# Expert slots of two units with 512 columns, V masks of the last units on ScalarE, and new step orders, in a decoder layer on eight cores

## The chip, the cores and the metric

The kernel runs on the eight NeuronCores of one Trainium2 chip; cores 0 to 3 lie on one die, 4 to 7 on the other. Every core computes 8 of the 64 sequences with the same program and the same weights, and the cores exchange nothing. The time is that of the slowest core in microseconds of device time. Before the change it is 226.67 us (median of 2 runs, 226.45 to 226.88).

## The reference

The layer computes, for 64 sequences of 128 positions and 128 features in float32:

```
local  = chunk_attention(x, windows of 16)                 # 16 heads of 8, self attention
atrous = the same on x taken every third position
x1 = layernorm(x + (local + atrous) @ Wo.T + bo)
x2 = layernorm(x1 + softmax((x1 Wxq + b)(ctx Wxk + b).T / sqrt(128)) (ctx Wxv + b))   # 77 context positions
cw = softmax(x2 w_router) * softmax(x2 w_gating / 0.1);  cw = cw / (sum(cw) + 1e-9)    # 8 experts
y  = sum over e of cw[e] * ((silu(x2 w_gate[e]) * (x2 w_up[e])) @ w_down[e])           # 128 -> 512 -> 128
out = layernorm(x2 + y)
```

All 8 experts are computed for each position; the router only weighs them.

## The kernel before, in words

A core works on four *units* of two sequences (256 positions). Each unit goes through attention (self and cross) and then through the experts. Two sets of attention buffers alternate (`k = u % 2`), with two PSUM banks each, `pair[k]` (A and B). The experts have three PSUM banks `ring[0..2]` for gate and up, and `y_ps` for down.

No scheduler decides the order. `ORDER` holds for each engine a list of steps, written out; `plan` turns it into calls. `q:2` is step `q` of unit 2; `gate`, `up`, `down`, `silu`, `h`, `high`, `low`, `y` and `add` are steps of the experts and are counted in order. Every engine goes through its list strictly in order and waits on semaphores: a step whose operand is late holds up all that stand behind it.

Attention steps of a unit, with their engines: `q`, `k`, `vs` (projections on TensorE, evicted by ScalarE or VectorE); `qe0`, `qe1` (GpSimd spreads Q by heads); `sc0`, `sc1`, `scl` (scores, TensorE), `sm*` (maximum and subtraction, VectorE), `e*` (exponential, ScalarE); `rs`, `nm0` (sums and product, VectorE), `nm1` and `pz` (product and zeroes, GpSimd), `tr0`, `tr1` (transposes, VectorE); `v0` to `v4` (V with the rows of each window and a mask by heads); `av0`, `av1` (P*V, TensorE), `oc*` (eviction), `wo` (output projection, then residual and statistics on VectorE), `pow1` (GpSimd), `ln1` (ScalarE); then cross attention `x1t`, `qx`, `sx`, `ex`, `pt`, `ax`, `pow2`, `ln2`; `x2t` (transpose of x2), `th` and `tl` (its split, below), `rt` and `cw` (router). For units 2 and 3, V goes out to memory and comes back spread (`vo`, `vi`, 18 transfers, SyncE), and the steps `v0` to `v4` mask it in place on VectorE (line 837).

The experts work in fp32r with split operands: x = high + low. One product is three matmuls (`three`, lines 555 to 557): high by high, low by high, high by low. ScalarE rounds the high part of a weight (`piece`, line 743), GpSimd subtracts it (`piece`, line 1049); for the hidden tiles the same is done by `high` (line 757) and `low` (line 1056). One expert step covers 256 of the 512 hidden columns for the 256 positions of one unit, as two halves side by side in one bank:

```
for i in range(PAIR):
    ins = three(ring[(2 * at + up) % 3][:, i * TOKU:(i + 1) * TOKU], (e, int(up)),
                (n % FC * PAIR + i) * P, x2H[:, f, :], x2L[:, f, :], True, True)
```

So each of `gate`, `up` and `down` is 6 matmuls of 256 columns; an expert of a unit has 2 such steps. ScalarE then takes `silu` of the gate, VectorE multiplies by up (`h`, line 944), `high` and `low` split it, `down` accumulates both steps in `y_ps`. VectorE multiplies the result by the router's weight (`y`, line 956; the weight is loaded from memory by SyncE, step `share`), GpSimd sums (`add`, line 1063). `gate` n waits for `h` n-2, `up` n for `silu` n-1, `silu` n for `down` n-4, and the first `down` of an expert for the `y` before. After a unit's eight experts come `yt` (transpose), `r3` (residual, statistics), `pow3`, `fin` and `store`. Units follow one another: all experts of unit 0, then of unit 1, and so on, while the attention of the next units runs between their steps.

`fill` steps are matmuls of 512 columns on a tile of zeroes (line 625), put where TensorE would have nothing to do in the start.

Of the kernel before, what the change touches and what calls it, by code (L numbers as in the profile page):

```python
# [17 lines left out]
ALU = mybir.AluOpType  # L18
ACT = mybir.ActivationFunctionType
F32 = mybir.dt.float32  # L20
# [22 lines left out]
NCW = 4  # L43
# [20 lines left out]
        "sc1:2 scl:2 sx:1 down down gate pt:1 up down down gate up ax:1 gate up gate up down gate up down x2t:1 gate "  # L64
        "up gate up down down gate rt:1 q:3 up gate up down k:3 av0:2 av1:2 vs:3 gate up down gate wo:2 kv:3 up down "
        "down gate up gate up gate x1t:2 sc0:3 qx:2 down down sx:2 up gate up down down gate up down gate down up "
        "sc1:3 scl:3 yt pt:2 gate up gate ax:2 down down up gate up gate down down up gate up x2t:2 down gate up rt:2 "
        "down gate up gate down down up gate up gate up down gate down up av0:3 av1:3 down gate wo:3 down up gate up "
        "gate up down x1t:3 down gate up down down gate up gate up yt qx:3 gate sx:3 down up down gate pt:3 down down "
        "up gate up gate ax:3 up gate down down up gate up down down gate up x2t:3 gate up gate down down up gate up "  # L70
        "rt:3 down down gate up gate up gate down up gate down up gate up down down gate up yt gate up down down gate "
        "up down down gate up down gate up down gate up gate down up down gate up gate up gate down up gate down up "
        "down down down down yb yt"
    ),
    "ACT": (
        "q:0 vh:0 q:1 k:1 vh:1 e0:0 e1:0 el:0 piece piece piece piece piece piece piece piece piece kv:0 piece piece "
        "oc0:0 oc1:0 e0:1 e1:1 piece el:1 piece ln1:0 x1t:0 piece qx:0 piece ex:0 piece pt:0 kv:1 oc0:1 oc1:1 ln2:0 "
        "x2t:0 th:0 piece cw:0 q:2 silu silu piece vh:2 piece ln1:1 high high kv:2 silu piece x1t:1 silu high high "
        "qx:1 e0:2 e1:2 ex:1 el:2 silu pt:1 silu high high silu silu high high ln2:1 silu silu high x2t:1 th:1 silu "
        "silu piece cw:1 q:3 high piece high piece silu oc0:2 piece vh:3 high high silu silu silu ln1:2 high high "  # L80
        "high kv:3 x1t:2 qx:2 silu silu high high silu silu ex:2 silu high pt:2 high high silu silu high ln2:2 silu "
        "silu high high silu x2t:2 high high silu e0:3 e1:3 el:3 silu high silu high high silu silu silu th:2 cw:2 "
        "fin oc0:3 high high high silu silu high ln1:3 high silu silu high high silu x1t:3 high qx:3 silu ex:3 high "
        "silu silu high silu pt:3 high high silu high silu silu high ln2:3 silu high high fin silu x2t:3 th:3 silu "
        "high silu high cw:3 silu high silu high silu silu high high silu high silu high silu high high silu high "
        "silu silu high silu high fin high silu silu high silu high high silu high silu high fin"
    ),
# [1031 lines left out]
```

## Time and profile before

| what | value |
|---|---|
| median of two runs | 226.67 us |
| the profiled execution | 226.57 us |
| its span, slowest core (6) | 224.8 us |
| spans of the eight cores | 221.7 to 224.8 us |
| TensorE busy in it | 210.1 us |
| GpSimd busy | 182.5 us |
| VectorE, ScalarE busy | 147.6 us, 145.0 us |
| first expert matmul, core 6 | 49.42 us |

The span runs from the first to the last instruction of a core; the time contains what lies around it. "Busy" is the union of the durations of an engine's instructions. Matmuls overlap, so the pace of a run of them is read from their starts, not from their durations. In the timeline a row is a start, a duration, an engine, a line of the kernel, an operation, the tile written and the tiles read, and in brackets how long the engine had been idle and what ended it.

### The profile page before, as it was taken

The numbers are of one execution on the slowest core, as the hardware profiler recorded it, in microseconds if no ns is written. First come the engines' busy times: TensorE is split into PE (matmuls) and PEld (weight loads), VectorE is DVE, ScalarE is ACT, GpSimd is POOL, SyncE is SP. The second block draws the span as 40 slices with busy tenths as digits, with TensorE's granted clock in tenths as the row PEclk, the third lists the DMA queues.
The fourth block names the chain that finished last, engine by engine and source line by source line (L and its number), as shares of the span: only waits on it lengthen the run. The fifth ranks groups of instructions, "written<-read, shape, count | busy, mean of one in ns | idle before, by whom it ended". The sixth has DMA issues, their size and how long they took to land.

```text
span 224.8 us, 4998 instructions; the slowest of 8 cores (221.7 to 224.8 us)
## 1 busy us (share of the span) xinstructions
PE 210.1 (93%) x1818; PEld 200.3 (89%) x1818; DVE 147.6 (66%) x351; ACT 145.0 (65%) x292; POOL 182.5 (81%) x181
## 2 busy tenths in 40 slices
PE   8699688879999999999999999999999999999990
PEld 6489685769999999999999999999999999999980
DVE  0669989649589699834599989745464463734332
ACT  3349375579977589275856968866766884455620
POOL 2889959999999939999767998895696856889871
PEclk9979699999999999999999999999999999999998
DMA  6999910020433600422442010230110005112000
GB/s 169 257 347 327 324 42 1 0 60 1 79 97 104 134 0 1 74 65 81 127 86 38 11 24 0 41 76 29 26 25 26 0 3 102 40 50 50 0 0 23
DMA packets 13400, 16.53 MB, mean 74 GB/s; under 512 B 1696, under 2 KB 12096, under 8 KB 13376
## 3 DMA queue, kind: packets, MB, share of 16 engines
q1 hardware_dynamic: 12704, 15.00, 25.2%
q0 software_dynamic: 144, 0.59, 1.2%
q10 hardware_dynamic: 528, 0.63, 0.9%
q8 instruction: 14, 0.23, 0.4%
q14 instruction: 10, 0.08, 0.1%
HBM read 15.36 MB, written 0.85 MB: 72 GB/s over the span
## 4 chain that ended last, share of the span: by engine, by line
PE 79%; DVE 12%; ACT 3%; POOL 3%; issue 2%; POOLq 0%; DVEq 0%; ACTq 0%
PE ring L555 13%; PE ring L556 12%; PE ring L557 12%; PE y_ps L555 7%; PE y_ps L557 6%; PE y_ps L556 6%; PE pair L513 5%; PE pair L423 3%; DVE Vst L837 2%; DVE wide L876 2%; POOL wide L1024 2%; PE y_ps L625 2%; DVE sh L944 1%; PE ring L423 1%; PE pair L530 1%
## 5 line engine op out<-in xcount | busy, mean ns | idle before, releaser
L1056 POOL TENSOR_TENSOR hL<-sh,hH 128x512 fp32r<-128x512 f32 x64 | 82.8, 1308 | 15.5 <-ACT hH L757 15.2
L555 PE MATMUL ring<-x2H,wH 128*128 128x256 f32 x256 | 74.3, 290 | 0.2 <-DVE sh L944 0.2
L556 PE MATMUL ring<-x2L,wH 128*128 128x256 f32 x256 | 72.4, 283 | 0.0
L557 PE MATMUL ring<-x2H,wL 128*128 128x256 f32 x256 | 72.3, 283 | 0.0
L944 DVE TENSOR_TENSOR sh<-sh,ring 128x512 f32<-128x512 f32 x64 | 43.5, 683 | 31.5 <-PE ring L557 21.3
L751 ACT ACTIVATE sh<-ring 128x512 f32<-128x512 f32 x64 | 38.0, 596 | 34.7 <-PE y_ps L557 17.1
L555 PEld LDWEIGHTS ring<-x2H,wH 128*128 128x128 f32 x256 | 48.9, 191 | 1.1 <-issue 0.5
L556 PEld LDWEIGHTS ring<-x2L,wH 128*128 128x128 f32 x256 | 49.0, 191 | 0.1
L557 PEld LDWEIGHTS ring<-x2H,wL 128*128 128x128 f32 x256 | 48.9, 191 | 0.0
L757 ACT CAST hH<-sh 128x512 fp32r<-128x512 f32 x64 | 38.5, 617 | 9.3 <-DVE sh L944 9.0
L555 PE MATMUL y_ps<-hH,wH 128*128 128x256 f32 x128 | 37.9, 296 | 0.5 <-DVE yexp L956 0.5
L556 PE MATMUL y_ps<-hL,wH 128*128 128x256 f32 x128 | 36.2, 283 | 0.0
L557 PE MATMUL y_ps<-hH,wL 128*128 128x256 f32 x128 | 36.2, 282 | 0.0
L1049 POOL TENSOR_TENSOR wL<-wraw,wH 128x512 fp32r<-128x512 f32 x24 | 31.7, 1339 | 3.7 <-ACT wH L743 3.5
L555 PEld LDWEIGHTS y_ps<-hH,wH 128*128 128x128 f32 x128 | 24.4, 191 | 1.1 <-DVE yexp L956 0.7
L556 PEld LDWEIGHTS y_ps<-hL,wH 128*128 128x128 f32 x128 | 24.4, 191 | 0.0
L557 PEld LDWEIGHTS y_ps<-hH,wL 128*128 128x128 f32 x128 | 24.4, 191 | 0.0
L1063 POOL TENSOR_TENSOR ysum<-ysum,yexp 128x256 f32<-128x256 f32 x27 | 20.9, 774 | 3.5 <-DVE yexp L956 2.3
L1024 POOL TENSOR_TENSOR wide<-score,pa 128x1152 f32<-128x1152 f32 x8 | 17.3, 2181 | 4.7 <-ACT score L666 4.7
L956 DVE TENSOR_TENSOR yexp<-y_ps,cwb 128x256 f32<-128x256 f32 x28 | 11.8, 420 | 10.5 <-PE y_ps L557 9.7
L513 PE MATMUL pair<-wide,Vst 128*128 128x128 f32 x112 | 15.9, 298 | 1.8 <-DVE wide L876 1.8
L513 PEld LDWEIGHTS pair<-wide,Vst 128*128 128x128 f32 x112 | 14.6, 209 | 2.4 <-DVE wide L876 2.2
(150 smaller groups left out, 338.2 us busy)
## 6 DMA issues: line engine op xcount, KB each, us to landing
wraw<-weights SPq DMA_DIRECT2D x8, 768.0 KB, 17.0
cwb<-cwd SPq DMA_DIRECT2D x32, 128.0 KB, 3.7
Vst<-vd SPq DMA_DIRECT2D x36, 64.0 KB
selR<-sel POOLq DMA_DIRECT2D x1, 576.0 KB, 8.8
xrow<-x_in SPq DMA_DIRECT2D x4, 128.0 KB, 7.0
pb<-packB ACTq DMA_DIRECT2D x1, 392.0 KB, 4.9
xT<-xT_in SPq DMA_DIRECT2D x3, 128.0 KB, 4.3
out<-ysum SPq DMA_DIRECT2D x3, 128.0 KB, 2.1
```

The lines of the kernel that those rows point to most:

```text
L513: mm(dst, Vst[k][:, U * j + b, :], Pt[k][:, b, j].rearrange("p s x k -> p x s k"), start=j == 0, stop=False)
L555: mm(dst, wH[(slice(None), *w)][:, a:a + P], rh, start=start, stop=False)
L556: mm(dst, wH[(slice(None), *w)][:, a:a + P], rl, start=False, stop=False)
L557: return mm(dst, wL[(slice(None), *w)][:, a:a + P], rh, start=False, stop=stop)
L751: sc.activation(sh[:, n % 4, :], ring[2 * at % 3][:, :], ACT.Silu).then_inc(silu_ready, 1)
L757: sc.copy(hH[:, n % 4, :], sh[:, n % 4, :]).then_inc(hH_ready, 1)
L944: ve.tensor_tensor(sh[:, n % 4, :], sh[:, n % 4, :], ring[(2 * at + 1) % 3][:, :], ALU.mult)\
L956: ve.tensor_tensor(yexp[:, n % 2] if n else ysum[:, f % 2], y_ps[:, 0:TOKU].rearrange("p (b t) -> p b t", b=U), cwb[:, at % NCW, :, :], AL ...
L1024: po.tensor_tensor(Qbd[k][:, b], Qr[k][:, b].rearrange("p j (s k) -> p (j s) k", s=WIN) .unsqueeze(2).broadcast_to([P, n, QUAD, CHUNK]), h ...
L1049: po.tensor_tensor(wL[:, n // 3, n % 3, :], wraw[:, n // 3, n % 3, :], wH[:, n // 3, n % 3, :].bitcast(F32), ALU.subtract).then_inc(piece_ ...
L1056: po.tensor_tensor(hL[:, n % 4, :], sh[:, n % 4, :], hH[:, n % 4, :].bitcast(F32), ALU.subtract)\
L1063: po.tensor_tensor(ysum[:, f % 2], ysum[:, f % 2], yexp[:, e % 2], ALU.add).then_inc(sum_done, 1)
```

## The change

1. **Slots.** The experts no longer follow unit by unit. A list of 20 slots sets what is worked on: unit 0 alone with experts 0 to 3; units 0 and 1 together with experts 4 to 7; units 1 and 2 with 0 to 3; units 2 and 3 with 4 to 7; unit 3 alone with 0 to 3. A slot of two units has 4 steps instead of 2, each with one 128-column piece of the weights for 512 positions. `y`, `add` and `share` go by slots (20, 18 and 20 instead of 32, 27 and 32 instructions; those of two units are twice as wide, and four adds are written as two instructions or one by the buffers). Three sum buffers stand for two, eight router buffers for four; to make room `selR` and `idle` lie in the router buffers' place.
2. **Masks.** Step `vm` on ScalarE masks V of units 2 and 3 in four activations each; VectorE's `v0` to `v4` of these units are gone.
3. **Small steps.** The negated mean is made by VectorE (in `stats`) instead of GpSimd; the router's weights take 8 operations with 5 waits between them instead of 9 with 8; `th` reads PSUM directly, and the full copy of x2's transpose follows after `tl`.
4. **Orders.** All five lists are new.

```diff
+ALONE = 4
+def slots(units, experts):
+    first, rest = range(ALONE), range(ALONE, experts)
+    out = [((0,), e) for e in first]
+    for f in range(units - 1):
+        out += [((f, f + 1), e) for e in (first if f % 2 else rest)]
+    return out + [((units - 1,), e) for e in (rest if units % 2 else first)]
...
+        def ffn_weights(t, c):
+            us, e = SLOTS[t]
+            if len(us) == 2:
+                return [(slice(0, U * TOKU), c * P)]
+            return [(slice(i * TOKU, (i + 1) * TOKU), (c * PAIR + i) * P) for i in range(PAIR)]
...
-                    for i in range(PAIR):
-                        ins = three(ring[(2 * at + up) % 3][:, i * TOKU:(i + 1) * TOKU], (e, int(up)),
-                                    (n % FC * PAIR + i) * P, x2H[:, f, :], x2L[:, f, :], True, True)
+                    for cut, w in ffn_weights(t, c):
+                        ins = three(ring[(2 * at + up) % 3][:, cut], (e, int(up)), w,
+                                    x2H[:, toks, :].rearrange("p u t -> p (u t)"), x2L[:, toks, :].rearrange("p u t -> p (u t)"), True, True)
...
+                        for v in us:
+                            if t == FIRST[v] and c == 0:
+                                pe.wait_ge(x2L_ready[v % SETS], v // SETS + 1)
...
+                elif name == "vm":
+                    act.wait_ge(v_landed[k], 16 * NBLK * WIN * g)
+                    own = Vst[k][:, :, :].rearrange("p n (x y d) -> p (n x) y d", x=QUAD, y=QUAD)
+                    for y in range(QUAD):
+                        ins = sc.activation(own[:, :, y, :], own[:, :, y, :], ACT.Copy, scale=rowy[:, y:y + 1])
+                    ins.then_inc(vst_ready[k], NVR)
...
-                return ve.tensor_scalar(var, m[:, :, 1], EPS, None, ALU.add)
+                ve.tensor_scalar(var, m[:, :, 1], EPS, None, ALU.add).then_inc(var_sem, 1)
+                ve.tensor_scalar(shift_, m[:, :, 0], -1.0, None, ALU.mult).then_inc(mean_sem, 1)
...
-                    sc.copy(x2H[:, u, :].rearrange("p (b t) -> p b t", b=U), x2T[k])\
+                    sc.copy(x2H[:, u, :].rearrange("p (b t) -> p b t", b=U), two(A, P))\
```

Of the new lists one line is shown, TensorE's from unit 0's end on: `rt:0 q:2 k:2 gate up vs:2 gate up gate x1t:1 up gate qx:1 up sx:1 kv:2 sc0:2 sc1:2 pt:1 gate scl:2 ax:1 down down up gate up gate x2t:1 down down rt:1 q:3 up gate up gate k:3`.

VectorE between the split of x2 of unit 0 (`x2L`) and the first product of the experts (`sh`), before; `lmax0` and `lg0` are the router's logits of unit 0, `keys1` the residual of unit 1:

```order
L890 TENSOR_TENSOR keys1<-pair1,xrow1 128x256
L802 BN_STATS bst1<-keys1 128x6 x2
L804 MEMSET pause 128x1
L806 BN_AGGR mv1<-bst1 128x2 x2
L808 TENSOR_SCALAR vareps1<-mv1 128x2
L919 TENSOR_TENSOR x2L<-pair0,x2H 128x256
L913 TENSOR_REDUCE lmax0<-pair0 128x4
L914 TENSOR_TENSOR lg0<-pair0,lmax0 128x32
L818 TENSOR_SCALAR keys0<-pair0,pa,bkq 128x288 x4
```

and now:

```order
L1024 TENSOR_TENSOR x2L<-pair0,x2H 128x256
L993 TENSOR_TENSOR keys1<-pair1,xrow1 128x256
L904 BN_STATS bst1<-keys1 128x6 x2
L906 MEMSET pause 128x1
L908 BN_AGGR mv1<-bst1 128x2 x2
L910 TENSOR_SCALAR vareps1<-mv1 128x2
L911 TENSOR_SCALAR shift1<-mv1 128x2
L1018 TENSOR_REDUCE lmax0<-pair0 128x4
L1019 TENSOR_TENSOR lg0<-pair0,lmax0 128x32
```

Unit 1's residual and statistics, with one row more, have moved from ahead of the split to between the split and the router's logits.

ScalarE around the masks of unit 2 (`Vst0`), now; `lg1` is unit 1's router, `hH` the high part of a hidden tile, `sh` the silu, `KxT1` and `Vx1` keys and values of unit 3:

```order
L840 ACTIVATE lg1<-lg1 128x2x8
L769 ACTIVATE Vst0<-Vst0,pa 128x72x8 x4
L787 COPY x2<-pair1 128x256
L859 CAST hH<-sh 128x512
L853 ACT_TABLE_LOAD
L853 ACTIVATE sh<-ring1 128x512
L859 CAST hH<-sh 128x512
L790 ACTIVATE KxT1<-pair1,pa 128x154
```

Before, no row on `Vst0` stood in this list: it had after `lg1` three rows that evict unit 3's Q, and then `hH` and weight pieces in turn. Four activations now stand ahead of the next `hH`.

TensorE where the first slot of two units begins, now; `ring<-x2H,wH` and the two rows behind it are the three matmuls of one product:

```order
L626 MATMUL ring<-x2H,wH 128x256
L627 MATMUL ring<-x2L,wH 128x256
L628 MATMUL ring<-x2H,wL 128x256
L626 MATMUL ring<-x2H,wH 128x512
L627 MATMUL ring<-x2L,wH 128x512
L628 MATMUL ring<-x2H,wL 128x512
L505 MATMUL pair<-xT,pa 128x288
```

The last three rows of 256 columns end `up` 7; the three of 512 are all of `gate` 8, which was six rows of 256 before; `k` of unit 3 follows.

## Rows read from the trace of the kernel before

**Rows 1.** Page: busy us (share of the span) and instructions of each engine.
```profile
PE 210.1 (93%) x1818; PEld 200.3 (89%) x1818; DVE 147.6 (66%) x351; ACT 145.0 (65%) x292; POOL 182.5 (81%) x181
```

**Rows 2.** Windows: stretch, its length, busy us per engine (instructions), TensorE clock, DMA, GB/s.
```profile
20.00:40.00 20.00, 16.60 (x146) 14.30 (x142) 17.84 (x31) 11.80 (x31) 16.88 (x16) 0.91 0.42 145
...
60.00:80.00 20.00, 19.79 (x171) 19.27 (x167) 16.90 (x36) 13.87 (x26) 19.01 (x18) 1.00 0.42 107
```

**Rows 3.** Timeline of TensorE, its last steps ahead of the experts and the first gate.
```profile
49.15 0.65 PE L441 MATMUL pair<-xT,pa 128*128 128x288 f32 x2
49.42 0.50 PE L555 MATMUL ring<-x2H,wH 128*128 128x256 f32 x1
```

**Rows 4.** Chain of waits in order of time: start, us, engine, tile, line.
```profile
204.94 0.23 PE y_ps L555
...
218.29 0.22 PE pair L600 x2
...
220.73 0.20 POOL shift L1006
```

**Rows 5.** Groups of instructions by line, TensorE, whole span: count, busy us, mean ns.
```profile
L555 PE MATMUL ring<-x2H,wH 128*128 128x256 f32 x256 | 74.3, 290 | 0.2 <-DVE sh L944 0.2
L555 PE MATMUL y_ps<-hH,wH 128*128 128x256 f32 x128 | 37.9, 296 | 0.5 <-DVE yexp L956 0.5
```

**Rows 6.** Timeline of TensorE inside a run of expert matmuls.
```profile
200.46 0.28 PE L555 MATMUL ring<-x2H,wH 128*128 128x256 f32 x1
200.58 0.28 PE L556 MATMUL ring<-x2L,wH 128*128 128x256 f32 x1
```

**Rows 7.** Cores: span and mean granted clock.
```profile
core 2: 221.7 us, clock 0.994
core 6: 224.8 us, clock 0.980
```

**Rows 8.** Window of core 6 at the lower clock (columns as in rows 2).
```profile
25.00:28.00 3.00, 3.00 (x15) 3.00 (x16) 2.92 (x5) 0.00 (x0) 3.00 (x4) 0.50 0.92 323
```

**Rows 9.** Timeline of TensorE in narrow windows: starts of two fills, three matmuls apart.
```profile
34.35 0.63 PE L625 MATMUL ring<-idle 128*128 128x512 f32 x2
...
35.05 0.63 PE L625 MATMUL ring<-idle 128*128 128x512 f32 x2
```

**Rows 10.** Timeline of TensorE: an f32 matmul's first record, and both records.
```profile
154.90 0.38 PE L530 MATMUL pair<-keys,pb 128*128 128x256 f32 x1
154.90 0.60 PE L530 MATMUL pair<-keys,pb 128*128 128x256 f32 x2
```

**Rows 11.** Timeline of VectorE: around the first gate, and unit 1's split.
```profile
46.56 0.42 DVE L890 TENSOR_TENSOR keys<-pair,xrow 128x256 f32<-128x256 f32 x1 [2.27 <-PE pair L523]
47.82 0.17 DVE L808 TENSOR_SCALAR vareps<-mv 128x2 f32<-128x2 f32 x1
48.64 0.19 DVE L914 TENSOR_TENSOR lg<-pair,lmax 128x32 f32<-128x32 f32 x1
76.77 0.42 DVE L919 TENSOR_TENSOR x2L<-pair,x2H 128x256 fp32r<-128x256 f32 x1 [0.32 <-ACT x2H L731]
```

**Rows 12.** Groups by line, VectorE: masks of units 2 and 3, product `h`.
```profile
L837 DVE TENSOR_TENSOR Vst<-Vst,pa 128x512 f32<-128x512 f32 x8 | 6.3, 814 | 0.0
L944 DVE TENSOR_TENSOR sh<-sh,ring 128x512 f32<-128x512 f32 x64 | 43.5, 683 | 31.5 <-PE ring L557 21.3 <-ACT sh L751 9.4 <-DVE keys L860 0.2
```

**Rows 13.** Groups by line, ScalarE and GpSimd: high parts, table loads, low parts.
```profile
L757 ACT CAST hH<-sh 128x512 fp32r<-128x512 f32 x64 | 38.5, 617 | 9.3 <-DVE sh L944 9.0
L751 ACT ACT_TABLE_LOAD x8 | 10.3, 1283 | 0.1
L1056 POOL TENSOR_TENSOR hL<-sh,hH 128x512 fp32r<-128x512 f32 x64 | 82.8, 1308 | 15.5 <-ACT hH L757 15.2
```

**Rows 14.** Chain of waits: last scores of unit 2. Timeline of SyncE's queue: scatter of V.
```profile
58.94 1.67 PE pair L423 x40
...
58.32 11.65 SPq L362 DMA_DIRECT2D Vst<-vd  x18
```

More of the change, by code:

```diff
@@ L78 @@
[L78 to L86, printed above, removed]
[4 rows of a table added]
+        "oc0:2 piece piece piece silu high silu ln1:2 x1t:2 high qx:2 silu ex:2 high high e0:3 e1:3 el:3 silu silu "
@@ L87 @@
+        "silu high high silu silu high silu high silu high high silu high silu fin high fin fin"
     ),
     "DVE": (
[6 rows of a table removed]
-        "fin"
[6 rows of a table added]
     ),
     "POOL": (
-        "qe0:0 qe1:0 qe0:1 qe1:1 pz:0 xb:0 piece piece nm1:0 piece piece piece piece pz:1 piece pow1:0 piece piece "
-        "nm1:1 x1b:0 xb:1 piece piece piece pow2:0 piece piece piece piece qe0:2 pow1:1 qe1:2 x1b:1 low low low piece "
-        "piece low pz:2 nm1:2 xb:2 low low pow2:1 piece add low low piece low piece piece add piece low piece add low "
@@ L131, in plan @@
         else:
-            f, n = divmod(n, PER_UNIT.get(name, 16))
-            steps.append(("ffn", units - 1 if (engine, name) in ONLY_LAST else f, (name, n)))
-    return steps
+            steps.append(("ffn", 0, (name, n)))
+    return steps
+def slots(units, experts):
[4 more added lines that the diff above has]
+    return out + [((units - 1,), e) for e in (rest if units % 2 else first)]
 def rows_of(j):
@@ L167, in build_decoder @@
     FC = F // P // PAIR
-    NCH = E * FC
+    SLOTS = slots(UNITS, E)
+    STEPS = [(t, c) for t, (us, e) in enumerate(SLOTS) for c in range(FC * len(us))]
+    FIRST = [min(t for t, (us, e) in enumerate(SLOTS) if u in us) for u in range(UNITS)]
+    FINAL = [max(t for t, (us, e) in enumerate(SLOTS) if u in us) for u in range(UNITS)]
+    HOLD = 3
     TOKU = U * P
@@ L194, in build_decoder @@
         bias_ps = ring[1]
+        rest_banks = (y_ps, ring[0])
         h_at = -(-nc.sbuf_base // 32) * 32
@@ new lines, in ffn_step @@
+                    before = [v for v in range(n) if cwb_span(v) & cwb_span(n)]
+                    if before:
+                        sp.wait_ge(y_taken, before[-1] + 1)
+                    at = cwb_at_slot(n)
+                    sp.dma_start(cwb[:, at:at + len(us), :, :].rearrange("p s b t -> p s (b t)"),
+                                 cwd[us[0]:us[-1] + 1, U * e:U * (e + 1), :].rearrange("s b t -> s (b t)").unsqueeze(0)
+                                 .broadcast_to([P, len(us), TOKU])).then_inc(cwb_in[at], 16)
+                elif name == "store" and n + 1 < UNITS:
+                    sp.wait_ge(out_ready, n + 1)
+                    sp.dma_start(out[U * n:U * (n + 1)].rearrange("b t d -> t b d"), yo[:, n % HOLD, :, :])\
@@ L551, in unit_step, with weights_ready @@
                 ins.then_inc(pe_done[k], 1)
+            def weights_ready(n):
+                pooled = sum(v < n for v in POOL_PARTS)
+                if pooled:
+                    pe.wait_ge(piece_lo, pooled)
             def three(dst, w, a, rh, rl, start, stop):
```

300 lines of the change are left out of this document (182 added, 118 removed), and 27 rows, old and new, of the table ORDER.

## The prediction

> **What bounds the kernel now.** I read the page's summary first. TensorE is busy for 210.1 of the 224.8 us span, GpSimd for 182.5, VectorE and ScalarE for under 150 each [rows 1]. By stage it is the same everywhere but at the start: from 60 us on TensorE has 19.8 us and more of every 20, while between 20 and 40 us it has 16.6 [rows 2]. So time is lost in two ways only: the first expert matmul starts late, or TensorE's own work is long.
>
> The first expert matmul of the slowest core starts at 49.42 us [rows 3]; the closing matmuls follow the last expert work at 218.1 (in the chain their first stretch starts at 218.29 [rows 4]). In between lie 168.7 us. The expert matmuls are 1152 of 256 columns (768 that write `ring`, 384 that write `y_ps` [rows 5]). Inside a run of them one starts 0.12 us after another [rows 6], so they need 138.2 us. Attention work of units 1 to 3 on TensorE takes about 25.5 us by its starts in the timeline, which leaves some 5 us: about 1 us of it after the last `up`, where TensorE waits for the chain ScalarE, VectorE, ScalarE, GpSimd, and some 1.5 us at changes of kind of matmul. There is little waiting left to remove behind 49 us.
>
> The cores differ by 3.1 us: 221.7 (core 2) to 224.8 (core 6) [rows 7]. Core 6 ran at a granted clock of 0.50 in parts of the start, 1.2 instead of 2.4 GHz, one of them in the P*V matmuls of unit 0 [rows 8]. The time is that of the slowest core, so this is in the base.
>
> **Base.** The profiled execution took 226.57 us against a median of 226.67, so the sum carries over as it stands.
>
> **The change, part by part.**
>
> *512 columns.* Twelve of the 20 new slots serve two units. Each has 4 steps of gate, up and down, each of 3 matmuls: 432 matmuls of 512 columns stand where 864 of 256 stood; the 8 single slots keep 288 of 256. In the trace of before only fills have 512 columns in the same format (fp32r), with a weight load each; they start at 34.35 and, three later, at 35.05 [rows 9], 0.233 apart. Two of 256 need 0.240. From above the price is bounded by that 0.240 (no gain), from below by matmuls of 256 columns in f32, whose second record starts 0.60 - 0.38 = 0.22 after the first [rows 10]. I take 0.233, since the fill is the same format and width. 432 x 0.007 = **-3.0 us**; the bounds are 0 and -8.6. As TensorE is full there, this lies wholly on the path.
>
> The page "TensorE: Matmul & The Clock Gate" of the Trainium skill (section "Back-to-back issue gap") gives N/2.4 + 2.5 ns from start to start, so 109 for 256 columns and 216 for 512. The rows disagree, with 120 and 233; by the rule alone the change would win 1.2 us, by its 216 against the row's 120 it would win 10.5.
>
> *Fewer hand-overs of `y_ps`.* The first `down` of each expert waits for VectorE's read of the tile. Such first matmuls stand in the chain with 0.2 us and more [rows 4] instead of 0.12. 32 become 20: 12 x 0.08 = **-1.0 us**; bounds 0 and -1.5.
>
> *The first expert matmul.* VectorE now does unit 1's residual and statistics (`wo:1`) between `tl:0` and `rt:0`; before they stood ahead of `tl:0`, in a wait. They run from 46.56 to 47.99 [rows 11], 1.43 us, plus 0.17 for the new product with -1. TensorE's `k:2`, and behind it gate 0, wait for `rt:0`. The high half is now rounded straight from PSUM, which takes one copy of 0.37 out of the way. VectorE's `rt:0` thus ends near 50.05 instead of 48.83, and `k:2`, which started 49.15 [rows 3], starts just behind it: **+1.0 us**. The earlier start-up nets out to nothing on a core with slow stretches: unit 0's softmax comes earlier, since fewer masks stand ahead of its sums, but `v2:0`, `v3:0`, `sm0:1` and `v4:0` now stand between its product and its transposes, and `rs:1`, `nm0:1` ahead of `wo:0`. On a core without slow stretches I count up to 1.7 us later; it has 1.7 to 3 us of room below core 6. Bounds -1 and +2.5.
>
> *Masks to ScalarE.* VectorE loses 8 masks at 0.814 us [rows 12] and 2 of half their width, about 8 us in all. ScalarE gets 8 activations of 576 elements. None is in the trace; a copy of 512 takes 0.617 [rows 13], so 0.69 each, 2.8 us a unit; from above I allow twice that. Two table loads of 1.283 go (16 become 14). Neither engine is the bound, so the sums cost nothing; what counts is the queue. Behind `vm:2` stand `vh:3`, `high` 6, a table load, `silu` 8 and `high` 7; `low` 6 on GpSimd waits for `high` 6, `down` 6 on TensorE for `low` 6. TensorE reaches `down` 6 only after P*V of unit 2, 4 us that start when the masks end, and that covers `low` 6. If the masks took twice as long, 2.8 us would reach TensorE.
>
> *Waits that the denser first phase adds.* Single slots hold only 8 steps, so unit 1 must be ready after 8 gates instead of 16. On TensorE that is 20 pieces (8 gates, 8 ups, 4 downs) at 6 x 0.12 = 0.72, 14.4 us, and about 7 us of attention, 1.67 of it the second part of unit 2's scores [rows 14]. I stepped the four queues through this stretch with the durations of the rows. (a) The first `silu` stands behind `cw:0`, `q:2` and a table load of 1.283, so `up` 1 waits: 0.4 more than now. (b) `sc1:2` waits for ScalarE's `kv:2`, now behind `ex:1` and its table load: 0.4. (c) `wo:2` and `up` 10 behind ScalarE's masks and weight pieces: 0.5. (d) `up` 13 waits for `silu` 12, behind three exponentials and a table load: 0.5. (e) GpSimd has rounded 13 weight pieces instead of 16 when the experts start, since it waited for `nm1:1` and `pow1:0`; at about the 1.308 of a `low`, which is a subtraction of the same size [rows 13], it is 4 us late, most of it hidden while TensorE has gates: 0.4. Together **+2.2 us**, bounds 0 and +6. After unit 3's attention GpSimd needs 1.308 for a `low` and some 0.35 for its share of an add, against 2.1 us of TensorE a step, so I expect no more waits there.
>
> *The rest.* The negated mean leaves GpSimd, 0.20 us [rows 4] in each normalisation; the last one is on the path: **-0.2 us**. The shorter router chain, SP's fewer and wider loads (20 for 32; 8 buffers for 4) and later stores are hidden: VectorE is idle 31.5 us ahead of its `h` products [rows 12], and the scatter of V, 18 transfers over 11.65 us [rows 14], is issued some 5 us ahead of the masks. Without that cover, its lateness would go to `vm:2` one to one.
>
> Sum: -3.0 - 1.0 + 1.0 + 2.2 - 0.2 = -1.0, **225.6 us**.
>
> **Rivals.**
>
> *A, the wide matmuls run at the f32 pace.* 0.22 instead of 0.233 takes another 5.6 us: 220.0. For it speaks that f32 matmuls show less overhead per column; against it, the fill is the nearer row. Chance 0.15. The page's 216 ns stands beside this rival.
>
> *B, unit 1 comes too late (slower).* Before, its last split `x2L` started 27.35 us after the first expert matmul (49.42 to 76.77 [rows 3, 11]) and ended 0.42 later, and nothing needed it sooner. By my stepping it now ends about 20 us after, while TensorE wants it at 23. It decides from 23 us on: if the chain keeps its 27.8, gate 8 waits 4.8 us, TensorE has nothing else in order, and the time is 230.4. For it: VectorE, ScalarE and GpSimd now have unit 2's scores in the same stretch, and VectorE's operations stretch beside GpSimd's: a mask of 512 columns took 0.814, a product `h` of the same size 0.683 [rows 12]. Against: its two waits for ScalarE stand earlier in the queue. Chance 0.17.
>
> *C, the order pays and costs nothing.* Without the waits of (a) to (e) and the later start: 222.4. Chance 0.10: VectorE has less to do, but each wait above has a named queue.
>
> *D, nothing changes in the pitch* (0.24): 228.6. It is in the forecast's own range.
>
> **Chances and range.** The forecast, with its own range 222.5 to 229.5, has 0.58. The range that leaves out 2 in 10 reaches into A and B: 220.5 to 230.5. About 2% (4.5 us) is what a measurement of this kernel can tell from no change, so faster means under 222.1 and slower over 231.2. Faster: most of A and a part of C, 0.20. Slower: B with more waits behind it, or twice the mask time, 0.12. Same: 0.68.
>
> **What would show it.** Starts of `ring` matmuls of 512 columns 0.233 apart (0.22 is A, 0.24 is D); the first expert matmul of the slowest core at 50 to 51 us; unit 1's `x2L` ending within 23 us of it and no gap on TensorE ahead of the first 512-column gate (a gap there is B); gaps of under 1 us at `up` 1, `sc1:2`, `wo:2`, `up` 13; masks on ScalarE of 0.6 to 0.8 us each; no wait on TensorE of over 0.5 us once unit 3 is done, up to the last four `down` pieces. I am wrong if the pitch is right and TensorE still idles over 5 us between 50 and 120 us, or if the slowest core's start moves by over 2.5 us either way.

## The result, and the profile after

The forecast was 225.6 us, 1.0 us faster. The change is slower: the ratio to the kernel before is **1.0122, interval 1.0096 to 1.0149**, which is 2.8 us of 226.7. It lies within the 2% that I called no change and inside the range, but on the other side of it. The profiled execution took 229.45 us at a span of 227.7, against 226.57 and 224.8. (Ratios and counts of cores here leave out executions in which one die ran slower as a whole.)

The page of the changed kernel first, its busy line (as [rows 1]), the slices of TensorE and of its granted clock, and the chain's share by engine:

```profile
PE 208.2 (91%) x1386; PEld 177.3 (78%) x1386; DVE 139.2 (61%) x339; ACT 147.6 (65%) x298; POOL 177.7 (78%) x163
...
PE   8598869979999999999499999999999999999991
...
PEclk9999976999999999999979999999999999999998
...
PE 57%; DVE 16%; DMA 8%; SPq 7%; ACT 5%; POOL 3%; issue 3%; ACTq 0%; POOLq 0%; DVEq 0%
```

TensorE has less to do, yet slice 20, near 110 us, falls to 4 tenths, and the clock's digit drops just behind it. The chain now holds 15% of DMA and SyncE's queue. The cores (as [rows 7]):

```profile
core 0: 227.7 us, clock 0.974
core 1: 223.1 us, clock 0.996
core 2: 224.9 us, clock 0.983
core 3: 221.0 us, clock 0.996
core 4: 224.7 us, clock 0.983
core 5: 227.1 us, clock 0.986
core 6: 223.0 us, clock 0.996
core 7: 227.0 us, clock 0.988
```

This is the main reading. Core 3 is 0.7 us faster than the fastest core of before (221.7 [rows 7]), close to the forecast's 1.0. The cores are 6.7 us apart instead of 3.1, and the slowest sets the time. All executions say the same: the fastest of the eight cores took 222.0 us before and 221.6 after (medians of 69 and 40 executions), the slowest 225.1 and 227.6.

What stretched the slow cores, on core 7, in the timelines of TensorE, ScalarE and SyncE's queue:

```profile
108.23 0.39 PE L628 MATMUL ring<-x2H,wL 128*128 128x512 f32 x1
112.13 0.59 PE L626 MATMUL ring<-x2H,wH 128*128 128x512 f32 x1 [3.52 <-ACT sh L853]
```

```profile
108.83 2.77 ACT L769 ACTIVATE Vst<-Vst,pa 128x576 f32<-128x576 f32 x4 [3.98 <-DMA Vst<-vd]
111.51 0.57 ACT L853 ACTIVATE sh<-ring 128x512 f32<-128x512 f32 x1
```

```profile
85.38 0.38 SPq L430 DMA_DIRECT2D cwb<-cwd  x1
85.87 16.09 SPq L405 DMA_DIRECT2D Vst<-vd  x18
```

`up` 18 (the expectations below say gate 18) waits for `silu` 17, `silu` 17 stands behind the masks of unit 3, and these wait 4 us for the scatter of V. Its 18 DMAs, issued behind a share of 256 KB, take 16.1 us to issue and about 7 more to land. On core 3 the issue takes 12.2 us and nothing waits. Start-to-start, the gap at this place is 3.1 to 3.7 us on cores 0, 5 and 7, 1.2 to 1.4 on 1, 4 and 6, nothing on 2 and 3. On cores 0 and 7 a stretch of 3.4 us at half clock follows, another 1.7 us (core 0, then core 3, windows as in [rows 2]):

```profile
112.00:116.00 4.00, 3.32 (x10) 2.39 (x11) 3.29 (x5) 2.98 (x7) 2.10 (x2) 0.71 0.01 4
```

```profile
112.00:116.00 4.00, 4.00 (x31) 3.55 (x30) 2.59 (x9) 3.73 (x9) 4.00 (x4) 1.00 0.00 0
```

The other loss is the start. The first expert matmul of core 0 and of core 3 (as [rows 3]):

```profile
50.90 0.49 PE L626 MATMUL ring<-x2H,wH 128*128 128x256 f32 x1
```

```profile
49.26 0.49 PE L626 MATMUL ring<-x2H,wH 128*128 128x256 f32 x1
```

On cores without a stretch at half clock it was at 46.3 to 47.1 before and is at 49.3 to 49.9 now. Part of that shows in two rows of core 3 that begin 10 ns apart, VectorE's and GpSimd's normalisation of unit 0's scores:

```profile
17.80 1.77 DVE L968 TENSOR_TENSOR score<-score,keys 128x576 f32<-128x576 f32 x1
```

```profile
17.79 1.17 POOL L1153 TENSOR_TENSOR score<-score,keys 128x576 f32<-128x576 f32 x1 [0.27 <-DVEq L964]
```

Before, on core 2, VectorE began first and GpSimd's took longer (so on seven of the eight cores):

```profile
20.34 0.80 DVE L865 TENSOR_TENSOR score<-score,keys 128x576 f32<-128x576 f32 x1
```

```profile
20.46 1.70 POOL L1035 TENSOR_TENSOR score<-score,keys 128x576 f32<-128x576 f32 x1
```

The eighth is core 6, the slowest, from which the forecast read its start. It had the long row on VectorE already, for unit 0 alone:

```profile
21.39 1.77 DVE L865 TENSOR_TENSOR score<-score,keys 128x576 f32<-128x576 f32 x1
```

In the changed kernel all eight cores have it for both units: the slowest core had paid one of the two before, the others neither. Whoever starts second takes longer. The page "SBUF — State Buffer" of the Trainium skill (section "SBUF: two separate sides") says that the two engines share a pair of ports, that the operation that begins first holds it to its end, and that the other blocks; the rows agree nearly (0.8 + 1.0 make GpSimd's end on the one side; on the other VectorE needs 0.6 us behind GpSimd's 1.2, where it takes 0.76 by itself).

### The profile page after: what moved, and what is told of

Same layout as the page of the kernel before. It is cut to its first block, busy times and chain, and to the rows that moved or that the text cites. A ratio compares the mean times of both kernels' runs of the same rounds, so it can differ in the third digit from the quotient of the medians.

```text
span 227.7 us, 4095 instructions; the slowest of 8 cores (221.0 to 227.7 us)
## 1 busy us (share of the span) xinstructions
PE 208.2 (91%) x1386; PEld 177.3 (78%) x1386; DVE 139.2 (61%) x339; ACT 147.6 (65%) x298; POOL 177.7 (78%) x163
## 4 chain that ended last, share of the span: by engine, by line
PE 57%; DVE 16%; DMA 8%; SPq 7%; ACT 5%; POOL 3%; issue 3%; ACTq 0%; POOLq 0%; DVEq 0%
PE ring L626 10%; PE ring L628 10%; PE ring L627 10%; SPq L405 6%; PE y_ps L626 5%; PE y_ps L628 4%; PE y_ps L627 4%; DMA pb<-packB 3%; DMA Vst<-vd 3%; PE pair L578 3%; DVE wide L979 3%; POOL hL L1168 2%; DVE keys L962 2%; DVE score L968 2%; DVE Vst L940 1%
## 5 line engine op out<-in xcount | busy, mean ns | idle before, releaser
L626 PE MATMUL ring<-x2H,wH 128*128 128x512 f32 (+1 forms) x160 | 59.1, 370 | 3.1 <-ACT sh L853 3.0
L628 PE MATMUL ring<-x2H,wL 128*128 128x512 f32 (+1 forms) x160 | 56.1, 350 | 0.0
L627 PE MATMUL ring<-x2L,wH 128*128 128x512 f32 (+1 forms) x160 | 56.0, 350 | 0.0
L626 PEld LDWEIGHTS ring<-x2H,wH 128*128 128x128 f32 x160 | 30.4, 190 | 9.0 <-ACT sh L853 4.4
L628 PEld LDWEIGHTS ring<-x2H,wL 128*128 128x128 f32 x160 | 30.5, 190 | 4.1
L627 PEld LDWEIGHTS ring<-x2L,wH 128*128 128x128 f32 x160 | 30.4, 190 | 3.5
L626 PE MATMUL y_ps<-hH,wH 128*128 128x512 f32 (+1 forms) x80 | 28.9, 361 | 0.5 <-DVE yexp L1068 0.5
L627 PE MATMUL y_ps<-hL,wH 128*128 128x512 f32 (+1 forms) x80 | 27.8, 347 | 0.0
L628 PE MATMUL y_ps<-hH,wL 128*128 128x512 f32 (+1 forms) x80 | 27.8, 347 | 0.0
L845 ACT CAST wH<-wraw 128x512 fp32r<-128x512 f32 x24 | 13.6, 623 | 1.5 <-DMA wraw<-weights 1.4
```

The lines of the kernel that those rows point to most:

```text
L626: mm(dst, wH[(slice(None), *w)][:, a:a + P], rh, start=start, stop=False)
L627: mm(dst, wH[(slice(None), *w)][:, a:a + P], rl, start=False, stop=False)
L628: return mm(dst, wL[(slice(None), *w)][:, a:a + P], rh, start=False, stop=stop)
L845: sc.copy(wH[:, n // 3, n % 3, :], wraw[:, n // 3, n % 3, :]).then_inc(piece_hi, 1)
```

## The experiments

Theories that the expectations name. **W**: the sum missed because unit 3's scatter lands after its masks want it. **S**: the later start alone decides. **P**: the clash of the normalisations makes up most of the later start. **Q**: the order of the last steps ahead of the experts does. **C**: stretches at half clock ahead of the experts do. "Ratio" is to the kernel before.

**1. The share behind the scatter** (SyncE)

```
-xr:1 cs:1 share vi:3 share share cs:2
+xr:1 cs:1 vi:3 share share share cs:2
```

> The changed kernel, with SyncE's list alone altered: unit 3's scatter of V is issued right behind the copy-out of unit 1's combine weights, and the 256 KB share that stood between the two follows it. Theory W (the sum missed because the scatter of unit 3 lands after ScalarE's masks want it; a share in flight stretches its 18 issues to 12.3 to 16.1 us, and the idle time then lets the clock fall on some cores): the 18 issues take under 12.5 us on every core, no core's ScalarE waits more than 0.5 us ahead of unit 3's masks, TensorE's gaps of 1.2 to 3.5 us ahead of gate 18 are gone on all cores with the lowered clock behind them, and the slowest core is 2 to 4 us shorter: ratio to before 0.995 to 1.003, against 1.012 for the change. Rival S (the later start of the experts alone decides; the wait falls on time that other waits would take): the gaps move elsewhere and the ratio stays at 1.008 to 1.015. Rival M (the scatter is slow of itself, by traffic of all eight cores): the issues still take 13 to 16 us and the masks still wait 2 us or more on some cores.

Measured: 1.0197 (1.0127 to 1.0267). The scatter is issued in 10.5 to 11.3 us on all eight cores, so a share in flight is what stretches it; rival M falls. But the gap moved ahead, to 102 to 105 us (1.0 to 2.5 us on seven cores): VectorE's `y` of the first two-unit slot waits for the share. On core 5, VectorE's waits from 98 to 108 us (total, times, longest):

```profile
DVE yexp L1068 <- DMA cwb<-cwd: 3.0, 1, 3.0
```

W's time was wrong: two consumers, at 101.5 and 104 us, hang on one queue, and I had thought the share was needed much later.

**2. The masks later** (ScalarE)

```
-silu vm:3 silu ln2:2 silu silu high
+silu silu ln2:2 silu silu vm:3 high
```

> The changed kernel, with ScalarE's list alone altered: the four masks of unit 3 stand behind silu 17 to 19 and unit 2's second normalisation in place of ahead of them. Nothing reaches the scatter sooner. Theory W: the masks still start when the scatter lands (104 to 109.5 us), but TensorE has gates 18 and 19 and up 18 and 19 to do meanwhile, so the gap of up to 3.5 us shrinks to under 1.5 us, now ahead of the first P*V of unit 3, and the slowest core gains 1.5 to 3 us: ratio 0.998 to 1.006. Rival S: no gain, 1.008 to 1.015. Rival M changes nothing here. If the masks' own 2.8 us on ScalarE were the cost and not the scatter, the cores without a wait (3.5 us shorter than the slowest) would gain as much as the slowest.

Measured: 1.0251 (1.0193 to 1.0308). The masks begin at 110.4 to 113.9 us, when the scatter has landed everywhere, and their own 2.8 us are now bare on every core: a gap of 2.7 us ahead of P*V of unit 3 on all eight. On core 6:

```profile
113.28 0.46 PE L578 MATMUL pair<-wide,Vst 128*128 128x128 f32 x2 [2.53 <-ACT Vst L769]
```

On cores 0, 1, 2, 3, 6 and 7 new gaps follow at 172 us, up to 2.25. So the place of the masks is good; what they wait for is late.

**3. The normalisations apart** (GpSimd)

```
-pz:0 nm1:0 xb:0 lo:0 lo:1 lo:2 lo:3 pz:1 nm1:1 pow1:0 xb:1
+pz:0 xb:0 nm1:0 lo:0 lo:1 lo:2 lo:3 pz:1 pow1:0 nm1:1 xb:1
```

> The changed kernel, with GpSimd's list alone altered so that its normalisation of the second image's scores does not start together with VectorE's of the first (unit 0: behind a 1.2 us addition; unit 1: behind the rstd of unit 0). Theory P (of the 2.7 to 3 us by which the first expert matmul moved, 1.75 us is that VectorE's normalisation takes 1.77 us each when GpSimd starts its own within 10 ns of it, against 0.80 and 1.00 us before): the two instructions fall to 0.75 to 1.0 us, the first expert matmul of cores without a slow stretch comes at 47.4 to 48.2 us in place of 49.3 to 49.8, and the time falls by 1 to 2 us: ratio 1.003 to 1.008. Rival Q (the later masks of unit 1 and the reordered copies behind x2t:0 set the start): the two instructions may shrink, but the first expert matmul stays within 0.5 us of 49.3 to 49.8, ratio 1.009 to 1.015.

Measured: 1.0066 (1.0013 to 1.0119). VectorE's two instructions take 0.79 and 0.76 us on core 0, and cores without a slow stretch start their experts at 48.0 to 48.5. P holds for 1.2 to 1.4 of the 3 us; the rest was not taken apart. Unit 0's row on core 0, VectorE first by 0.14 us:

```profile
17.80 0.79 DVE L968 TENSOR_TENSOR score<-score,keys 128x576 f32<-128x576 f32 x1
```

```profile
17.94 1.69 POOL L1153 TENSOR_TENSOR score<-score,keys 128x576 f32<-128x576 f32 x1
```

**4. The first gate ahead of `rt:0`** (TensorE)

```
-x2t:0 wo:1 rt:0 q:2 k:2 gate up vs:2
+x2t:0 wo:1 gate up rt:0 q:2 k:2 vs:2
```

> The changed kernel, with TensorE's list alone altered: the first gate and up stand ahead of rt:0, q:2 and k:2 in place of behind them. Theory Q (the last 2 us ahead of the first expert matmul are the chain th, tl, copy, rt:0, and the two projections that stand ahead of it on TensorE, while the experts need th and tl only): the first expert matmul of cores without a slow stretch moves from 49.3 to 49.8 us to 47.3 to 48 us; the time falls by 0.5 to 1.5 us if nothing behind rt:0 is late (ratio 1.005 to 1.010), and by nothing if the combine weights of unit 0, now 1.4 us later, or silu 0 behind them take it back (ratio 1.009 to 1.015). Theory W says nothing of this run: its gaps at unit 3 stay.

Measured: 1.019 (1.0112 to 1.0267). The first expert matmul of core 2, which had no slow stretch, comes at 47.8 us, as Q says, and that is worth nothing: `rt:0`, `q:2` and `k:2` now lie behind it, and two new gaps (0.85 and 0.65 us at 50 to 55 us) stand on every core. An earlier first matmul is no gain if work only changes sides.

**5 to 8. The scatter cut, and more on top.** Experiment 5 issues 10 of the scatter's DMAs (`va`) ahead of the copy-out, 4 (`vb`) between it and the share, 4 (`vc`) behind:

```
-vo:3 xr:1 cs:1 share vi:3 share
+vo:3 xr:1 va:3 cs:1 vb:3 share vc:3 share
```

> The changed kernel, with unit 3's scatter of V cut in three on SyncE: 10 of its 18 DMAs are issued ahead of the copy-out of unit 1's weights, 4 between the copy-out and the share (where SyncE only waits for the copy-out to land), 4 behind the share. Moving the whole share behind the scatter had taken away the masks' wait but made VectorE wait 2 to 3 us for that share at the first two-unit slot; here both should be in time. Theory W (two consumers, the masks at 104 us and that slot at 101.5 us, hang on one queue and neither has 3 us of room): the scatter is issued by 95 to 98 us and lands by 102 to 105 us, the share lands by 100 to 101 us, no core's TensorE has a gap over 1 us between 100 and 112 us, no core's clock falls there, the time from the first expert matmul to the last is 165 to 166.5 us on every core that keeps its clock, and the slowest core gains 2 to 3.5 us on the changed kernel: ratio to before 0.997 to 1.004. Rival S (the later start decides, and waits and clock merely move on): ratio 1.008 to 1.015.

Measured: 1.0115 (1.0042 to 1.0189), no gain. The masks wait no more than 0.5 us on any core; the share is late instead (gaps of 0.5 to 2.25 us at 101 to 105 us on six cores), and on five cores gaps follow at 170 to 182.

Experiment 6 adds the edit of experiment 3:

> Both edits together: the scatter in three parts and GpSimd's normalisation kept from starting with VectorE's. If the two are independent (theory W and theory P), the first expert matmul of cores without a slow stretch lies at 48.0 to 48.5 us and their spans at 219 to 220.5 us, and the slowest core is 1 to 1.5 us shorter than with the split alone: ratio 0.990 to 0.999. If the slowest core is set by slow stretches of the clock ahead of the experts (rival C), the gain over the split alone is under 0.5 us although the undisturbed cores gain 1.2 us.

Measured: 1.0025 (0.9974 to 1.0075), above the expected range and 0.9% less than experiment 5 (the intervals overlap a little). The starts are as expected (47.8 to 48.4 without a slow stretch), the gaps near 100 us still there (0.5 to 2.55 on seven cores).

Experiment 7 adds fills:

```
-av0:0 av1:0 wo:0 fill fill v0:1
+av0:0 av1:0 fill fill fill wo:0 fill fill fill v0:1
```

> The kernel before this one with four more of TensorE's idle fills (8 matmuls on a constant tile, written to a free bank) ahead of and behind wo:0, where it waits 1.7 and 0.5 to 1.5 us. Theory C (in the profiled executions of the changed kernel and of the experiments so far 24 of 40 cores had a stretch at half clock between 29 and 37 us, each 1.4 us or more of start; the idle stretches of TensorE ahead of it bring them on): under a third of the cores have such a stretch, the mean granted clock rises by 0.003 or more, and the slowest core gains 0.5 to 2 us: ratio 0.985 to 0.995. Rival: the stretches come as often as before, or the fills delay wo:0 and the ratio is 0.992 to 1.003.

Measured: 1.0016 (0.997 to 1.0062). In the profile no core has a slow stretch that begins between 28 and 37 us (in the changed kernel and experiments 1 to 4 it was 25 cores of 40, not 24), but five have one at 47 to 50. The rival holds: the stretch moved, the time did not.

Experiment 8 adds a later store of unit 0:

```
-cs:2 share share share share store share cs:3 share share
+cs:2 share share share share share cs:3 share store share
```

> The kernel before this one with unit 0's store issued two steps later on SyncE, behind unit 3's copy-out of weights and one share. In two of the experiments the copy-out of unit 3's weights (8 KB) took up to 9 us to land behind the 256 KB store and a share, and VectorE's two y steps at 172 and 181 us waited 1 to 3.7 us for the shares behind it; in the changed kernel itself one core of eight lost 0.6 us there. Theory W, here: no gap over 0.6 us at 170 to 185 us on any core, and the time is 0 to 0.7 us less than without it. Rival: no difference, or the store, now later, is waited for at the end.

Measured: 0.9964 (0.9919 to 1.0009), 0.5% less than experiment 7 (the intervals overlap). Seven cores have no gap at 165 to 185 us; on core 6 the rival shows, VectorE waits 2.1 us there for the store itself, TensorE 1.0.

**9. A short scatter, all else as changed.**

```
-for j in range(NBLK):
+for j in range(NBLK if u == 2 else 4):
```

(the masks' wait counts the 8 DMAs)

> The changed kernel with 8 of the 18 DMAs of unit 3's scatter of V issued, the other 10 left out (so unit 3's attention reads old values); every list and every wait stands as it was. It gives what the late scatter costs, with the share where it stands in the changed kernel. Theory W: the scatter lands by 101 us, ScalarE's masks of unit 3 wait nowhere, no core has a gap over 0.6 us at 100 to 112 us or a stretch at half clock behind it, and the slowest core gains 2 to 4 us on the changed kernel: ratio to before 0.995 to 1.004. Rival S (the later start and slow stretches ahead of the experts alone set the slowest core): the gaps go, but the ratio stays at 1.007 to 1.014.

Measured: 1.012 (1.0068 to 1.0172), no gain. The waits go as W says: no core has a gap at 100 to 112 us or a slow stretch behind it. W's gain does not come, though not for S's reason. TensorE reaches 168 us sooner and waits there: gaps at 168 to 179 us add up to 0.6 to 3.3 us on all eight cores. On core 2, TensorE and SyncE's queue:

```profile
171.15 0.50 PE L626 MATMUL y_ps<-hH,wH 128*128 128x512 f32 x1 [1.51 <-DVE yexp L1068]
...
180.13 0.41 PE L685 MATMUL y_ps<-pb,ysum 128*128 128x128 f32 x2 [1.47 <-DVE ysum L1070]
```

```profile
161.54 0.38 SPq L435 DMA_DIRECT2D out<-ysum  x1
161.97 0.53 SPq L430 DMA_DIRECT2D cwb<-cwd  x1
163.70 1.71 SPq L411 DMA_DIRECT2D cwd<-cwT  x4
171.04 19.61 SPq L430 DMA_DIRECT2D cwb<-cwd  x8
```

The first of the two waits is for the share at 161.97. It stands behind unit 0's store in SyncE's list, so it is issued only when unit 0 is done (with the store two steps later the five shares of this place go out between 121 and 137 us), and VectorE can use it at 170.4, 8.4 us after its issue. The second is for the share at 171.04. It waits for the copy-out of unit 3's weights, four DMAs of 2 KB, which land 5.6 us after their issue (171.04 - 165.41), behind the store and the share of 256 KB each. In experiment 10, on core 6, with neither ahead of them, it is 1.0:

```profile
162.22 2.71 SPq L411 DMA_DIRECT2D cwd<-cwT  x4
165.94 0.38 SPq L430 DMA_DIRECT2D cwb<-cwd  x1
```

The page "DMA: Bandwidth & Descriptors" of the Trainium skill (section "Queues, rings and completion order") says that each DMA engine takes the descriptors of a queue in order; 1.0 us without the two large transfers ahead and 2.0 or more with them agrees.

The order in the queue is only a part of the 5.6. On core 3 of the changed kernel the same transfers stand in the same order, and there the copy-out takes 2.0 us (166.76 - 164.71) and nothing waits:

```profile
160.85 0.38 SPq L435 DMA_DIRECT2D out<-ysum  x1
161.28 0.47 SPq L430 DMA_DIRECT2D cwb<-cwd  x1
163.01 1.70 SPq L411 DMA_DIRECT2D cwd<-cwT  x4
166.76 19.24 SPq L430 DMA_DIRECT2D cwb<-cwd  x8
```

The share at 161.28 lands 4.8 us after its issue; on the eight cores of the changed kernel this takes 4.8 to 7.3 us, in experiment 9 7.3 to 8.4.

**10. Scatter short, normalisations apart, store later.**

> The same with the short scatter (10 of unit 3's 18 DMAs left out), GpSimd's normalisation kept from starting with VectorE's, and unit 0's store issued two steps later. If the scatter's lateness, the clash of the two normalisations and the late copy-out behind the store are the three terms that the sum lacked, then the sum comes out: the cores end at 219.5 to 223 us, the slowest of them set by slow stretches ahead of the experts alone, and the ratio is 0.985 to 0.993. If there is a fourth term of 1 us or more, the ratio is 0.994 or more and the gaps show it.

Measured: 0.9932 (0.9889 to 0.9976). The cores end at 219.5 to 223.3 us; the slowest has its slow stretch at 11.7 us. Seven cores have no gap of 1 us left. Core 2 has one, the rival of experiment 8: VectorE waits there for the later store itself and TensorE loses 1.6 us.

```profile
175.67 0.42 DVE L1068 TENSOR_TENSOR yexp<-y_ps,cwb 128x256 f32<-128x256 f32 x1 [2.85 <-DMA out<-ysum]
```

It is not the slowest core (222.1 us), so the time does not show it.

**11. The same with all 18 DMAs**, cut at 2, 4 and 12:

> All 18 DMAs issued: unit 3's scatter with 2 ahead of the copy-out of unit 1's weights, 4 between the copy-out and the share, 12 behind the share; GpSimd's normalisation apart; the store two steps later; no added fills. The cut at 10, 4 and 4 left the scatter in time and made the share land 0.5 to 2.5 us late for the first two-unit slot (gaps at 100 to 103 us). Theory W: here the share lands about 3 us sooner and the scatter 3 us later than with that cut, each gap at 100 to 110 us stays under 1.5 us, and the ratio is 0.988 to 0.997. Rival: the two transfers need more time than there is whatever their order, the gap only moves from the one to the other, and the ratio is 0.995 to 1.003.

Measured: 0.9935 (0.9894 to 0.9977), 225.06 us median: **faster than both kernels**, than the one before by 0.65%. The largest gap at 100 to 110 us is 0.89. Seven cores lie within 1.8 us; core 3 had a slow stretch at 10.7 us:

```profile
core 0: 221.8 us, clock 0.992
...
core 3: 223.5 us, clock 0.990
...
core 6: 220.0 us, clock 1.000
```

**12. The masks one `silu` later on top.**

```
-silu vm:3 silu ln2:2 silu silu high
+silu silu vm:3 silu ln2:2 silu high
```

> The kernel before this one with unit 3's masks one silu later on ScalarE (behind silu 17, ahead of silu 18 and unit 2's second normalisation). Theory W: the masks want the scatter at 106 us in place of 104, ScalarE idles there 0.9 us anyway, so waits for the scatter vanish and the 2.8 us of masks delay gate 19 or the first P*V by 0.5 to 1.5 us on every core instead: the same ratio within 0.004. Rival: the masks are exposed again (2.7 us on every core, as with the masks behind silu 19), ratio 0.006 or more above.

Measured: 0.9926 (0.9882 to 0.9969), the same.

**13 and 14. One cause left in place.** Experiment 13 has edits 3 and 8 with the scatter as the change issues it; 14 has the short scatter and edit 8, with the clash.

> The changed kernel with GpSimd's normalisation apart and unit 0's store two steps later; unit 3's scatter of V as the change has it, all 18 DMAs in one piece behind the share. Against the run with the balanced cut (0.9935) it gives what the late scatter is worth once the other two are gone. Theory W (the late scatter costs the slowest cores 3 to 3.7 us, and more where the clock falls behind the gap; with the whole scatter short but the store in place its gain was taken back at 170 and 179 us): gaps of up to 3.6 us ahead of gate 18 stay on some cores, no gap over 0.6 us at 165 to 185 us on most, ratio 0.998 to 1.006. Rival S2 (the scatter never mattered, the store and the normalisation are all): ratio 0.990 to 0.996.

Measured: 1.0052 (1.0018 to 1.0086). Gaps of 1.4 to 3.5 us at 107 to 113 us stand on six cores, three of them with a slow stretch behind. Core 6:

```profile
111.12 0.50 PE L626 MATMUL ring<-x2H,wH 128*128 128x512 f32 x1 [3.38 <-ACT sh L853]
```

> The changed kernel with the short scatter (10 of unit 3's 18 DMAs left out) and unit 0's store two steps later; GpSimd's normalisation starts together with VectorE's, as in the change. Against the run that has the normalisation apart as well (0.9932) it gives what the clash is worth alone. Theory P: the first expert matmul of cores without a slow stretch is back at 49.2 to 49.8 us and the ratio is 0.997 to 1.003. Rival: the start matters less than the waits, ratio 0.992 to 0.996. Against the short scatter with the store in place (1.012) it shows whether the copy-out behind the store is what took the scatter's gain: theory W says 0.009 to 0.015 less.

Measured: 0.9969 (0.993 to 1.0008). Seven cores have a slow stretch between 30 and 40 us; the eighth, whose stretch begins only at 49.2, is back at 49.6 us. The later store is waited for here as well: TensorE loses 1.6 us near 178 on core 0, the slowest.

Together, with the other two causes gone: the late scatter costs 1.0052 - 0.9935 = 1.2% (2.6 us), the store ahead of a share and the copy-out 1.012 - 0.997 = 1.5% with the clash still there (3.4 us), the clash 0.9969 - 0.9932 = 0.4% (0.8 us; the intervals overlap). The clash is the only one of the three that gains when it is removed alone: 0.6% (experiment 3; the intervals overlap). The two DMA waits are not additive. With the other two causes in place the late scatter costs nothing (1.0122 and 1.012), and with the scatter late the place of the store costs nothing that can be told (1.0066 and 1.0052, experiments 3 and 13).

Why each hides the other is not shown. That a core which lost 3 us at 109 us finds its share at 170 because it comes later is not the reason: the share stands behind the store of the same core and moves with it, and core 3 of the changed kernel, which lost nothing, found it in time as well. What differs is how long the share takes to land. By each core's own start, the eight cores issue this store within 6.6 us of one another in the changed kernel, within 8.5 in experiment 3, and in both the middle core's share takes 5.0 to 5.1 us; in experiment 9 they come within 1.8 us, and it takes 8.0 (experiments 2 and 5, which have gaps at 170 us too: within 5.0 and 4.0 us, and 7.7 and 7.2). So cores that are no longer spread by the late scatter may slow each other's transfers; no run changes the spread alone.

The clash may cost more on the slow cores than its own time. In the profiled executions with it (the changed kernel, experiments 1, 2, 4, 5, 9 and 14) 40 of 56 cores had a stretch at half clock that began between 28 and 37 us; without it and without added fills (3, 6 and 10 to 13) 14 of 48; before, 2 of 8. These are counts of one execution each, and what brings a stretch on stays open.

## Why the prediction missed, by its own steps

| Term | Forecast | Measured |
|---|---|---|
| 512 columns and hand-overs | -4.0 | -4.2 |
| First expert matmul, slowest core | +1.0 | +1.5 |
| Same, cores without a slow stretch | up to +1.7 more | +2.8 to +3.0 in all |
| Waits (a) to (e) | +2.2 | +0.6, what is left over |
| Masks and their scatter | 0 | +3.1, core 0 |
| Clock behind that gap | not in the sum | +1.7, core 0 |
| Tail | -0.2 | -0.1 |

*512 columns and hand-overs* held as a sum, by luck. Start to start an expert matmul took 124.4 ns on average before (core 2), hand-overs in it, so 1152 take 143.3 us. After (core 3) 432 of 512 columns take 235.4 ns each and 288 of 256 take 129.9: 139.1. Inside a run the pitch is 0.227, between my 0.233 and rival A's 0.22, which is 432 x (0.240 - 0.227) = 5.6 us of gain instead of 3.0; the hand-overs and other breaks between the runs, put at -1.0, took 1.4 us more (6.5 against 5.1):

```profile
131.96 0.39 PE L628 MATMUL ring<-x2H,wL 128*128 128x512 f32 x1
132.19 0.39 PE L626 MATMUL y_ps<-hH,wH 128*128 128x512 f32 x1
132.41 0.39 PE L627 MATMUL y_ps<-hL,wH 128*128 128x512 f32 x1
132.64 0.39 PE L628 MATMUL y_ps<-hH,wL 128*128 128x512 f32 x1
```

The 1.2 us that the forecast works out beside the page "TensorE: Matmul & The Clock Gate" of the Trainium skill (section "Back-to-back issue gap") is a slip: 432 x 2.5 ns are 1.1. The section also calls its formula that of a single matmul and gives 131 ns at 512 columns for a stream of weight loads and matmuls; the stream here has 227.

*The first expert matmul* was mis-sized. `wo:1` between `tl:0` and `rt:0` was seen, the clash was not: "the earlier start-up nets out" did not look at what GpSimd does while VectorE normalises. That the cores without a slow stretch come near the 2.7 us of the forecast (1.0 and up to 1.7) is luck, since 1.2 to 1.4 of their 2.8 to 3.0 is the clash, which is in no term of the sum. On these cores the "1.7 to 3 us of room" was all used.

*Masks to ScalarE* is **the step that failed**. The price of a mask was right (0.69 forecast; four take 2.77 us, which is 0.69 each, as they overlap):

```profile
L769 ACT ACTIVATE Vst<-Vst,pa 128x576 f32<-128x576 f32 x8 | 5.5, 765 | 3.5 <-DMA Vst<-vd 3.5
```

The cover was not. I wrote that the scatter "is issued some 5 us ahead of the masks" and named the lateness that would follow without it, for `vm:2`; I had counted the issue [rows 14] and neither the 7 us from the last issue to landing nor a wider share in the same queue, and I had looked at unit 2, not at unit 3. Unit 3's scatter and masks both moved ahead by some 10 us; from the last issue to the first mask were 9.6 us before (105.3 to 114.9, core 2), and where nothing waits now it is 6.6 (97.5 to 104.1, core 3). The paragraph on the rest called "SP's fewer and wider loads" and the "later stores" hidden. Both were as late as the scatter: the share of the first two-unit slot (experiments 1 and 5), and the share and the copy-out behind the store (experiment 9). So the step is the whole queue, put at nothing: on core 0 the late scatter took 3.1 us and the clock behind it 1.7, and no single repair of the queue gave time back (experiments 1, 5 and 9); the scatter cut and the store later together gave 1.3% on top of experiment 3 (1.0066 to 0.9935).

*Waits (a) to (e)* were over-sized: between 50 and 107 us no gap on core 3 reaches 0.5 us. From its first expert matmul to its last, that core takes 165.1 us against 168.7 (168.6 on core 2 before); of these -3.6, -4.2 are the matmuls, and the +0.6 left over is put down to the waits.

*Rival B* did not come: unit 1's `x2L` ends 19.7 us after the first expert matmul on core 0, as I stepped it, and no gap stands ahead of the first 512-column gate.

```profile
70.21 0.42 DVE L1024 TENSOR_TENSOR x2L<-pair,x2H 128x256 fp32r<-128x256 f32 x1
```

The terms of core 0, -4.2 + 1.5 + 0.6 + 3.1 + 1.7 - 0.1 = 2.6, stand against 2.9 measured (227.7 - 224.8). What I named as proof of error (over 5 us of idle time, or a start 2.5 us off on the slowest core) did not happen either; I had set those marks for the wrong waits. Left open is why the issue of the same scatter takes 12.2 us on one core and 16.1 on another.

## What to carry to other kernels

When an order is made denser, price each transfer from the end of what releases it to its landing, with the larger transfers ahead of it in the same queue, and set that against the new time of its consumer. Before calling a wait the cause, remove it alone and look for the next one: here neither of two DMA waits gave time back until the other was gone too. And read all cores, not the slowest: the fast one tells whether the sum was right, the spread tells what the sum lacked.

## What the runs showed of the hardware

- A DMA of the scatter (64 KB) takes 0.51 us to issue on a free queue, 0.65 with others in flight, and up to 2.97 behind a share of 256 KB; 18 of them 10.5 to 11.3 us or 12.2 to 16.1. Where the masks waited, the last landing came 6.3 to 7.0 us behind the last issue (changed kernel). A share of 256 KB behind a store of 256 KB landed 4.8 to 7.3 us after its issue in the changed kernel and 7.3 to 8.4 in experiment 9.
- Two operations of the same size, VectorE's and GpSimd's, that begin within 10 ns: 1.77 us for the second instead of 0.76.
- In the changed kernel and four others, gaps of 2.7 to 3.7 us near 110 us were followed by a stretch at 1.2 GHz in 14 of 20 cases, 3.4 or 6.8 us long; six times the clock stayed.
